# Order of three loads in Sync's queue: first-layer weights before the residual's rows of x

**Profiler page.** One profiled execution on the slowest core, in us unless ns is written; L12 is line 12 of the kernel. 1 busy time (PEld: TensorE's weight loads), 2 busy tenths in 40 slices (PEclk: granted clock), 3 DMA queues, 4 the chain that ended last, 5 costly groups with the idle time before them and its releaser, 6 DMA issues.

```text
span 93.1 us, 2542 instructions; the slowest of 8 cores (91.3 to 93.1 us)
## 1 busy us (share of the span) xinstructions
PE 86.6 (93%) x871; PEld 60.4 (65%) x871; DVE 75.6 (81%) x187; ACT 56.7 (61%) x176; POOL 33.7 (36%) x44
## 2 busy tenths in 40 slices
PE   5979999999999995999997999999999999999990
PEld 2326354543555883877976865667679677999980
DVE  0268999999989999496578799999999999944751
ACT  5004458478489496156521898999999892508520
POOL 4221007948949435702020228185642400032000
PEclk9999999999999999999999999999999999999999
DMA  1889605993654689400000002860004200000002
GB/s 48 97 242 314 227 6 144 173 115 70 144 86 112 87 198 314 163 0 7 0 0 0 3 11 67 189 260 0 11 0 83 71 0 0 0 7 0 0 0 70
DMA packets 5436, 7.73 MB, mean 83 GB/s; under 512 B 731, under 2 KB 4203, under 8 KB 5419
## 3 DMA queue, kind: packets, MB, share of 16 engines
q1 hardware_dynamic: 5424, 7.58, 34.4%
HBM read 5.07 MB, written 0.16 MB: 56 GB/s over the span
## 4 chain that ended last, share of the span: by engine, by line
PE 60%; DMA 13%; DVE 11%; ACT 5%; issue 4%; POOL 2%; SPq 2%; DVEq 0%; POOLq 0%; ACTq 0%
PE ps L1305 47%; DMA lay<-in_layers 9%; PE acc L1305 5%; DVE turns L1181 5%; DMA xtok<-in_x_rest 4%; PE ps L1425 3%; PE ps L1379 3%; DVE ss L1149 3%; POOL turns L671 2%; ACT L965 1%; SPq L855 1%; ACT sq L1014 1%; PE ps L1326 1%; ACT gl L1045 1%; ACT pw L1030 1%
## 5 line engine op out<-in xcount | busy, mean ns | idle before, releaser
L1305 PE MATMUL ps<-Wf,xs 128*64 128x128 f32 (+1 forms) x60 | 16.5, 432 | 0.6 <-DVE xs L1263 0.6
L671 POOL TENSOR_TENSOR turns<-turns,rn 128x512 f32<-128x512 f32 (+1 forms) x10 | 10.5, 1061 | 14.6 <-DVE rn L1167 14.4
L1030 ACT ACTIVATE pw<-ps,wmx 128x128 f32<-128x128 f32 (+1 forms) x40 | 13.9, 378 | 0.5 <-DVE wmx L1207 0.4
L1305 PE MATMUL acc<-zero 128*128 128x512 bf16 x36 | 11.3, 441 | 1.0 <-DVE zero L1064 1.0
L1181 DVE TENSOR_TENSOR turns<-ps,rt 128x1024 f32<-128x1024 f32 (+1 forms) x10 | 11.3, 1162 | 0.0
L1305 PE MATMUL ps<-cb 128*128 128x128 bf16 (+5 forms) x72 | 11.1, 258 | 0.0
L1014 ACT ACTIVATE sq<-ps 128x512 f32<-128x512 f32 (+1 forms) x11 | 6.2, 574 | 5.1 <-PE ps L1305 5.1
L662 POOL TENSOR_TENSOR turns<-turns 128x512 f32<-128x512 f32 x6 | 7.6, 1273 | 4.6 <-DVE turns L1181 4.6
L949 POOL TENSOR_TENSOR rl<-vl,mhalf 128x2 f32<-128x2 f32 (+1 forms) x4 | 2.5, 629 | 18.1 <-DVE vl L1233 18.1
L1305 PEld LDWEIGHTS ps<-Wf,xs 128*64 128x64 f32 (+1 forms) x60 | 6.4, 161 | 4.1 <-issue 3.5
L1030 ACT ACTIVATION_READ_ACCUMULATOR pw<-ps,wmx 128x1 f32 x40 | 8.9, 223 | 0.0
(11 more groups left out here) (132 smaller groups left out, 187.8 us busy)
## 6 DMA issues: line engine op xcount, KB each, us to landing
lay<-in_layers SPq DMA_DIRECT2D x2, 789.0 KB, 6.3
ve<-va SPq DMA_DIRECT2D x7, 128.0 KB, 2.4
Wf<-in_wqkv SPq DMA_DIRECT2D x3, 256.0 KB, 6.0
stk<-part SPq DMA_DIRECT2D x6, 128.0 KB, 3.9
Wf<-in_wqkv SPq DMA_DIRECT2D x1, 768.0 KB, 10.1
stq<-part SPq DMA_DIRECT2D x6, 80.0 KB, 3.2
after<-in_after SPq DMA_DIRECT2D x1, 224.0 KB, 7.4
cb<-in_masks SPq DMA_DIRECT2D x1, 224.0 KB, 7.1
```

The costliest lines, as they stand in the source:

```text
L671: eng.tensor_tensor(qk[:, b, hs, :], qk[:, b, hs, :], rn[:, b, hs].rearrange("p (h a) -> p h a", a=1).to_broadcast([P, hs.stop - hs.start, ...
L1030: act.activation(at, src[:, keys_of(n) * c:keys_of(n) * (c + 1)], ACT.Exp, bias=wmx[:, b, k:k + 1], accum_out=wsum[:, b, k:k + 1]).then_in ...
L1305: return pe.matmul(o, a, b, start=start, stop=stop)
```

**Starting point.**

- time, median of 3 (lowest, highest): 94.84 us (94.34, 95.09)
- the profiled execution: its time: 94.93 us
- its span, slowest core: 93.1 us (core 1)
- spans of cores 0 to 7: 91.5, 93.1, 92.4, 91.6, 92.2, 91.3, 92.5, 92.4 us
- granted TensorE clock, every core: 1.000
- TensorE matmuls, busy: 86.6 us (93%)
- VectorE, ScalarE, GpSimd, busy: 75.6, 56.7, 33.7 us
- share of the chain of waits: TensorE, DMA, VectorE: 60%, 13%, 11%
- share of the chain: the transfer `lay<-in_layers`: 9%
- wait of TensorE for that transfer, core 2, 4, 7: 0.2, 0.6, 0.4 us
- the same, cores 0, 3, 5: none

**Computes.**

```python
xn = _layernorm(x)
x = x + attn(xn, Wqkv, Wout, head_scales, head_dirs) + ffn(xn, wqkv, ..., wo, ..., w1, b1, w2, b2)

def _layer(x, wqkv, qs, ksc, wo, lg, lb, w1, b1, w2, b2):   # ffn: two of these
    q, k, v = split(shift_token(x) @ wqkv)
    q, k = rotary_xpos(l2norm(q) * qs, l2norm(k) * ksc)
    x = x + local_attention(q, k, v) @ wo
    h = layernorm(shift_token(x)) * lg + lb
    a, g = split(h @ w1 + b1)
    return x + (a * gelu(g)) @ w2 + b2
```

**Modification.** Two entries of ORDER, `load 18` and `load 13`, change places. Between the two places Sync has no other step, so its queue gets the weights first, then the two transfers of x. No engine but Sync has a part in either step.

```diff
 ORDER = """
 ...
-max 1 0, mask 2 1@6, max 1 1, weights 0 0, v 2, mmax 0 0@1, load 18, mmax 0 1@2, ropeT 2 0/D@4, weights 1 0,
-exp 1 0, ropeT 2 1/D@1, load 13, mmax 0 2@5, tables 1 0, load 15, weights 1 1/D, mmax 0 3@2, exp 1 1, wT 0 0@4,
+max 1 0, mask 2 1@6, max 1 1, weights 0 0, v 2, mmax 0 0@1, load 13, mmax 0 1@2, ropeT 2 0/D@4, weights 1 0,
+exp 1 0, ropeT 2 1/D@1, load 18, mmax 0 2@5, tables 1 0, load 15, weights 1 1/D, mmax 0 3@2, exp 1 1, wT 0 0@4,
 max 2 0, score 2, tables 1 1, max 2 1, wT 1 0@1, neg 1, wT 1 1@0, mmax 0 4@5, pv 0 0/D@4, pv 1 0/D@2, exp 2 0,
 weights 2 0, mmax 0 5@1, mmax 0 6@0, weights 2 1, mmax 1 0@5, wo 0 0@4, exp 2 1, wT 2 0@3, mmax 1 1@2, load 16,
 ...
 """
```

**Effect.** Run time went down by 0.54%.

| | before | after |
|---|---|---|
| time, median (lowest, highest) of 22 runs each | 94.73 us (94.04, 95.32) | 94.14 us (93.91, 94.81) |
| ratio, 95% interval | | 0.9946 (0.9929 to 0.9963) |
| the profiled execution: its time | 94.93 us | 93.99 us |
| its spans, cores 0 to 7 | 91.5, **93.1**, 92.4, 91.6, 92.2, 91.3, 92.5, 92.4 | 91.8, 91.9, 91.6, 92.1, 91.7, **92.2**, 91.3, 92.2 |
| chain of waits: TensorE, DMA | 60%, 13% | 71%, 7% |

The kernel is faster by 0.5%, with an interval clear of 1.

A forecast was written before the change was run, and what follows sets the result against it. TensorE, busy 93% of the span, was taken as the bound. The slowest core falls 0.8 us, from 93.1 to some 92.3; with some given back 0.65, so 94.84 - 0.65 = 94.2 us, between 93.4 and 95.0.

The forecast's parts named there:

- The main cause: At the first product with the first layer's weights, TensorE's 1.05 us wait on core 1 goes, as weights issue 1.15 us earlier.
- the lost time comes back in full: After that product TensorE runs its own work almost unbroken to 48.8, so core 1 keeps most of 1.05 us: 92.1.
- nothing larger could be had: Before the first product with the weights, TensorE has its own work to 36.19, so no more than 1.05 us goes.
- the gain ends at the next slowest core: Core 6 goes to about 91.7, core 2 stays near 92.2; the slowest falls from 93.1 to some 92.3, by 0.8 us.
- VectorE's reductions might give some back: Where VectorE's reductions of the same stage set the pace, some gain is given back: 0.65 taken instead of 0.8 us.
- the same 7.92 us from issue to landing: First layer's weights, issued at about 28.03 with unchanged flight, land at 35.95, before 36.19; sooner with less traffic ahead.
- The way to a slower kernel: Weights directly behind the copy of values hold it up, its windows start a microsecond later: 95.8 us; over 1% slower: 0.06.

**Why the prediction was right.**

- The main cause, as forecast: on five of eight cores TensorE stood still for the first layer's weights before the first output projection, for 1.05 us on the slowest core, and in the profiled execution after the change this wait is gone on all eight. The slowest span of the profiled execution went from 93.1 to 92.2 us (forecast: some 92.3), and the median time from 94.73 to 94.14 us (forecast: 94.2).
- That the lost time comes back in full: shown. From that product to the core's end it is 55.8 to 56.0 us on every core, with the wait or without. With the x rows loaded a second time ahead of the weights, six cores waited 0.90 to 1.78 us and the kernel took 95.56 us beside 94.33.
- That nothing larger could be had, because TensorE has work of its own up to that product: shown. With the weights issued about 3 us earlier still, the kernel took 0.9937 of the time before (0.9915 to 0.9960), beside 0.9946 (0.9929 to 0.9963) for the change. In the profiled executions of all four kernels without a wait, the change and three other orders of the same loads, the slowest span is the same 92.2 us.
- That the gain ends at the next slowest core, and not at the full 1.05 us of core 1: right as a sum, not core by core. Taking from each core of the profiled execution its own wait leaves 92.25 us on core 2, which had waited only 0.15 us, so some 0.85 of the 1.05 us could be had in that execution. But core 2 did not stay near 92.2, it ended at 91.6, and the slowest were cores 5 and 7 at 92.2, of which core 5 had ended at 91.3 without any wait. How early a core comes to this stage moves by up to 0.9 us from one execution to the next, and that the slowest was again at 92.2 is no merit of the forecast for core 2.
- The prediction lowered 0.8 to 0.65 us because VectorE's reductions might give some back. This was the right size for the wrong reason, so that 94.2 came within 0.1 us of 94.14 is partly luck: no core lost anything behind the product. The gain of the medians, 0.59 us, is smaller than the 0.85 us mostly because the profiled execution of before, at 94.93 us, was a slower one than its median, 94.73. Which core is the slowest differs between executions: in the 33 of the kernel before beside the experiments, each of the eight was at least once the slowest or level with it. How long cores waited in the executions without a trace is not known.
- The prediction let the weights take the same 7.92 us from issue to landing and said "with less traffic ahead of them, sooner" without a size. That was the other step that missed, to no harm: on the core it spoke of, core 1, they took 5.1 us, and the mean over the cores fell from 6.9 to 5.8 us. The change did two things and the prediction counted one: it moved the issue by 1.15 us, and it took 160 KB of x, still in flight when the weights were issued, from ahead of them. The second alone nearly suffices: with the weights issued only 0.3 us earlier than before but no x ahead of them, no core waited and the kernel took 94.00 us beside 94.33. The first alone should just suffice on core 1. With the weights issued 0.50 us after the copy of values that goes ahead of them in Sync's queue, 0.50 + 7.92 + 0.14 (from landing to the first product) = 8.56 us from that copy's issue, beside 8.57 us without a wait. That is worked out and was not run. The x rows now take 4.0 to 7.0 us in place of 1.9 to 3.5, which nobody waits for.
- The way to a slower kernel, that the large transfer holds up a copy of values in the same queue, did not come: in the change the copy is issued first and took 2.2 to 2.3 us as before. With the weights issued ahead of it, it was held up (3.3 to 6.2 us, landing 0.4 to 0.8 us after them on every core), and even there the time did not rise: on the core where it took 6.2 us its readers start 6.7 us after it has landed. The Trainium skill, DMA: Bandwidth & Descriptors, section "Queues, rings and completion order", says that each DMA engine takes the descriptors of one such queue in the order of the ring; both observations agree.

**What to carry to other kernels.**

Where one issuing queue carries both a large transfer with a reader soon and small ones with a reader late, the cost of the small ones ahead is their issue time (here 1.15 us for two) and, while they are in flight, a longer flight of the large one (here 1.1 us for 160 KB in the mean of eight cores; on three of them it was not longer). Look up in the timeline how long the reader would be busy with other work, on every core. The worth of the move is the slowest span less the slowest that is left when each core's own wait is taken off (here 93.1 - 92.25 us), and it is read from one execution, which may not be the median one. Past the point where the wait is gone, a still earlier issue gained nothing that these medians show. It may still shorten the tail: after the change the slowest core ended at 92.8 to 93.0 us in 3 of 22 executions, while with the weights earlier still, or with the x rows loaded 2 to 3 us earlier, none of 24 ended above 92.3. Whether a core waited in those three executions is not known, as none of them was traced, and the two sets ran at different times.

**What the runs showed of the hardware.**

- A second pair of x loads ahead of the weights added its issue time (0.96 us) but not to the mean flight: 6.9 us with one pair or two, 5.5 to 5.9 in the three kernels where the weights followed the copy of values with no x ahead or with x issued 2 to 3 us before them. These are means of eight cores in one execution each. Why the second pair did not lengthen the flight was not tried. A possible reason, read from core 5 there: the first pair landed at about 30.7 and 31.6 and the weights were issued at 30.45, so most of what was still in flight ahead of them was again one pair. The x rows are not all that counts: with the weights issued ahead of the last copy of values and with no x before them, the mean was 6.6 us.
- After the change the flight of the same 789 KB was near 5.0 us on cores 1, 2, 4 and 6 and near 6.5 us on cores 0, 3, 5 and 7, so each pair of neighbours (0 and 1, 2 and 3, 4 and 5, 6 and 7) had one quick and one slow core. The same was seen with the x rows loaded early (6.7 to 7.0 us on cores 0, 3, 4, 6; 4.7 to 5.5 on 1, 2, 5, 7). The Trainium skill, HBM Reference, "Specifications (TRN2)", says that the two cores of a domain share its bandwidth. That would fit, but no run here had one core of a pair idle, so it isn't shown. In both kernels the quick core of each pair was the one whose weights were issued earlier, counted from its own start (27.56 to 27.89 us beside 27.95 to 28.24 after the change). In the other four kernels this held in 10 of 16 pairs, so it is no rule.
